# Attention units in another order, negated maxima on GpSimd's DMA queue, and a reordered opening

**Trace summary.** How to read it: one execution, slowest core, us unless ns; L and a number is a source line. 1 busy time by engine, 2 the same in 40 slices (tenths; PEclk the granted TensorE clock), 3 DMA queues, 4 the chain that set the end, 5 groups by cost and what they waited for, 6 DMA issues and landing times. The chain is left out here.

```text
span 886.5 us, 23524 instructions
## 1 busy us (share of the span) xinstructions
PE 711.8 (80%) x9087; PEld 498.5 (56%) x9087; DVE 490.3 (55%) x1110; ACT 410.4 (46%) x593; POOL 402.4 (45%) x638
## 2 busy tenths in 40 slices
PE   5577899999998989995719999951998472999994
PEld 3223545454545455544719999940444371999994
DVE  7864556455555553506574555523599657455552
ACT  2254677767776767781113333312575111333331
POOL 2865252515252425242135666622596413566652
PEclk9797999999999999998558999985899655999997
DMA  6693444434343432003982222204000326222220
GB/s 181 142 208 119 92 137 86 137 73 144 81 142 81 142 75 41 8 3 60 276 151 66 64 66 68 64 19 107 1 0 1 59 37 112 60 65 63 66 62 2
DMA packets 67243, 74.50 MB, mean 84 GB/s; under 512 B 10811, under 2 KB 59581, under 8 KB 65024
## 3 DMA queue, kind: packets, MB, share of 16 engines
q1 hardware_dynamic: 59600, 57.80, 28.2%
q0 software_dynamic: 6240, 14.93, 6.2%
q10 hardware_dynamic: 1296, 0.27, 0.2%
HBM read 40.63 MB, written 32.80 MB: 83 GB/s over the span
## 5 line engine op out<-in xcount | busy, mean ns | idle before, releaser
L487 ACT ACTIVATE prob<-scores 128x768 f32<-128x768 f32 (+1 forms) x192 | 165.1, 882 | 73.6 <-PE scores L620 72.7
L429 POOL TENSOR_SCALAR_AFFINE_SELECT prob<-prob 128x256 f32<-128x256 f32 x256 | 100.5, 408 | 197.2 <-ACT prob L487 195.6
L1155 PE MATMUL ffn_up<-ffn_xTs,ffn_w1c 128*128 128x128 f32 x1248 | 156.5, 279 | 1.0 <-DVE ffn_xTs L1126 1.0
L1155 PEld LDWEIGHTS ffn_up<-ffn_xTs,ffn_w1c 128*128 128x128 f32 x1248 | 149.7, 196 | 1.5 <-issue 1.5
L668 PE MATMUL acc<-prob,vpad 128*32 128x64 f32 (+4 forms) x3072 | 131.2, 298 | 11.4 <-issue 11.4
L1101 ACT ACTIVATE ffn_sa<-ffn_up 128x512 f32<-128x512 f32 x78 | 46.6, 597 | 156.5 <-PE ffn_up L1155 156.5
L591 DVE TENSOR_REDUCE mx<-scores 128x8 f32<-128x1024 f32 x64 | 78.3, 1223 | 70.4 <-PE scores L649 70.4
L1166 PE MATMUL ffn_y_ps<-w2s,ffn_hgT 128*128 x624 | 90.0, 287 | 4.0 <-DVE ffn_hgT L1137 2.0
L1066 POOL DMA_INDIRECT ffn_xt<-ffn_xn_dram,tokens x78 | 76.2, 977 | 36.4 <-issue 23.2
L1166 PEld LDWEIGHTS ffn_y_ps<-w2s,ffn_hgT 128*128 128x128 f32 x624 | 75.6, 191 | 21.6 <-issue 21.5
L1137 DVE TENSOR_TENSOR ffn_hgT<-ffn_up,ffn_sa 128x512 f32<-128x512 f32 x78 | 53.9, 691 | 44.0 <-PE ffn_up L1155 44.0
(11 more groups left out here) (213 smaller groups left out, 1105.3 us busy)
## 6 DMA issues: line engine op xcount, KB each, us to landing
parts_dram<-parts SPq DMA_DIRECT2D x40, 256.0 KB, 2.9
ks<-parts_dram SPq DMA_DIRECT2D x16, 384.0 KB, 4.6
k2s<-parts_dram SPq DMA_DIRECT2D x14, 384.0 KB, 4.7
qs<-parts_dram SPq DMA_DIRECT2D x14, 384.0 KB, 4.6
parts_dram<-parts SPq DMA_DIRECT2D x40, 128.0 KB, 3.0
ffn_xn_dram<-xn SPq DMA_DIRECT2D x8, 516.0 KB, 11.7
ffn_xn_dram<-X SPq DMA_DIRECT2D x8, 512.0 KB, 11.1
w1s<-in_L_ffn_w_dram SPq DMA_DIRECT2D x8, 512.0 KB, 7.4
```

The source lines that it names most:

```text
L429: sel = nc.gpsimd.affine_select(out=m, in_=m, compare_op=ALU.is_ge, fill=0.0, base=0, pattern=[[0, 2], [1, P]], channel_multiplier=-1)
L487: nc.scalar.activation(prob[:, n % RP, a, :].rearrange("p (h n) -> p h n", h=2)[:, :, 0:w], sc[:, slot:slot + 2, 0:w], ACT.Square, bias=1. ...
L1155: mm = nc.tensor.matmul(up[:, s % 2, a, P * k:P * k + P], w1c[:, s % 2, a, P * k:P * k + P], xT[:, s % R, :], start=True, stop=True)
```

**Timings so far.**

| what | value |
|---|---|
| time, median of 3 runs | 894.75 us (890.19 to 895.49) |
| profiled execution | 888.22 us, span 886.5 us |
| TensorE busy | 711.8 us, 80% |
| VectorE busy | 490.3 us, 55% |
| ScalarE busy | 410.4 us, 46% |
| GpSimd busy | 402.4 us, 45% |
| attention ends (last output matmuls) | about 411 us |

**Computes.**

```python
def _L0_attn_a_ref(x, norm_w, Wq, Wk, Wv, Wqf, Wkf, Wout):
    h = rmsnorm(x, norm_w)                       # 16 heads of 8
    q = (h @ Wq).reshape(B, T, N_HEADS, HEAD_DIM)
    k = (h @ Wk).reshape(B, T, N_HEADS, HEAD_DIM)
    v = (h @ Wv).reshape(B, T, N_HEADS, HEAD_DIM)
    q_phi = taylor_feature_map(q @ Wqf)          # [1, x, x_i x_j]
    k_phi = taylor_feature_map(k @ Wkf)
    lin = linear_attention_causal(q_phi, k_phi, v).reshape(B, T, D_MODEL)
    win = sliding_window_attention(q, k, v)      # softmax, window of 64
    out = jnp.concatenate([lin, win], axis=-1) @ Wout
    return x + out

x = x + _L0_attn_a_ref(_layernorm(x), ...)
x = x + _L0_ffn_ref(_layernorm(x), ...)          # 8 experts, the best one
x = x + _L0_attn_b_ref(_layernorm(x), ...)       # RWKV
x = x + _L0_ffn_ref(_layernorm(x), ...)
```

**Modification.** Each batch from the second on takes its local units at places 5, 7, 11 and 15; batch 0 keeps its order. All side jobs stand at places 0 to 7, and batch 0's maxima stand two to a place at places 3 to 6. GpSimd's queue stores and loads the negated maxima, at places 2 and 3 (9 and 10 in batch 0). SyncE loads queries, then keys, then the linear keys of a coming batch, all after the batch's last unit. `acc` has one half for linear and one for local units. In the opening the fill of both key buffers moves from VectorE to ScalarE, the zeroing of the first value buffer from VectorE to GpSimd, and VectorE takes statistics and normalised tokens earlier.

```diff
+def unit_order(b):
+    if b == 0:
+        return list(range(UNITS))
+    local = {5: 0, 7: 1, 11: 2, 15: 3}
+    linear = iter(range(LIN_UNITS))
+    return [LIN_UNITS + local[pos] if pos in local else next(linear) for pos in range(UNITS)]
...
+    first = {0: [("turn", 2, 0)], 1: [("proj", 2, 0), ("proj", 2, 1)], 2: [("proj", 2, 2), ("v", 1, 0)], 7: [("negmax", 0, 0)]}
     for b in range(B):
...
+        later = {0: [("negmax", b, 0), ("turn", b + 2, 0)], 1: [("proj", b + 2, 0), ("proj", b + 2, 1)],
+                 2: [("norm", b - 1, 0), ("norm", b - 1, 1)], 3: [("proj", b + 2, 2)],
+                 4: [("norm", b - 1, 2), ("norm", b - 1, 3)], 5: [("v", b + 1, 0)],
+                 6: [("back", b - 1, 0), ("back", b - 1, 1)], 7: [("out", b - 1, 0)]}
+        for pos, n in enumerate(ORDER[b]):
+            jobs.append(("unit", b, n, 0, 0))
+            if b == 0 and 3 <= pos < 7:
+                jobs.append(("max", 0, 2 * pos - 6, 0, 4))
+            jobs.append(("unit", b, n, 1, 2))
+            if b == 0 and 3 <= pos < 7:
+                jobs.append(("max", 0, 2 * pos - 5, 0, 4))
+            for kind, c, m in (later if b else first).get(pos, []):
+                if c < B:
+                    extra(kind, c, m)
+            if pos >= 8 and b + 1 < B:
+                jobs.append(("max", b + 1, pos - 8, 0, 4))
...
# SyncE
-            load_k2(1)
             load_q(1)
             sp.wait_ge(pads_s, 2)
             load_k(1)
+            sp.wait_ge(q_loaded[1], LOADED)
+            load_k2(1)
             for b in range(B):
-                negmax(b)
...
-                    sp.wait_ge(exped, scores_read(b, NL - 1, 1))
-                    load_k2(b + 2)
                     sp.wait_ge(exped, scores_read(b, NU - 1, 1))
                     load_q(b + 2)
                     load_k(b + 2)
+                    load_k2(b + 2)
...
# GpSimd
             scales(2)
+            pad_values(0)
...
+            def store_negmax(b):
+                pool.wait_ge(split_s, b + 1)
+                nc.gpsimd.dma_start(negmax_dram[b], nm[:, b % 2].rearrange("k c q -> k (c q)")).then_inc(nm_stored[b % 2], 16)
+
+            def load_negmax(b):
+                u = b % 2
+                pool.wait_ge(nm_stored[u], 16 * (b // 2 + 1))
+                rows = negmax_dram[b].rearrange("(h k) (c f q) -> h f c k q", h=2, f=2, q=WIN)
+                for hh in range(2):
+                    lo = HALF * hh + ROWS
+                    for f in range(2):
+                        nc.gpsimd.dma_start(qs[u][lo:lo + PARTS, :, :].rearrange("c m (w f q) -> c f (m w) q", f=2, q=WIN)[:, f],
+                                            rows[hh, f]).then_inc(nm_loaded[u], 16)
+
             for kind, b, n, a, slot in jobs:
+                if kind == "unit" and a == 0 and PLACE[b][n] == (2 if b else 9):
+                    store_negmax(b)
+                if kind == "unit" and a == 0 and PLACE[b][n] == (3 if b else 10):
+                    load_negmax(b)
...
# ScalarE
+            act.wait_ge(one_s, 1)
+            for u in range(2):
+                nc.scalar.activation(ks[u][:], one[:].broadcast_to([P, WIN + NP * T]), ACT.Copy).then_inc(pads_s, 1)
...
# VectorE
-            V.memset(ks[0][:], 1.0).then_inc(pads_s, 1)
             statistics(0)
...
                 if kind == "k2weight":
+                    statistics(2)
                     tokens_in(1)
...
                 if (kind, b, n) == ("proj", 0, 2):
-                    statistics(2)
-                    ch.link(V.memset(vpad[0][:], 0.0))
...
-                if (kind, b, n) == ("proj", 1, 2):
-                    V.memset(ks[1][:], 1.0).then_inc(pads_s, 1)
                     tokens_in(2)
                     statistics(3)
+                if (kind, b, n) == ("proj", 1, 2):
                     statistics(4)
...
# TensorE, unit_sums
-                opens = (0, NL // 2, NL, NL + 2)
-                if n in opens and 4 * b + opens.index(n) >= 2:
-                    pe.wait_ge(copied, 4 * b + opens.index(n) - 1)
+                opens = {0: (b - 1, 0, 1), NL // 2: (b, 0, 0), NL: (b - 1, 1, 1), NL + 2: (b, 1, 0)}
+                if n in opens and opens[n][0] >= 0:
+                    pe.wait_ge(copied, copies(*opens[n])[0])
```

More of the change, by code:

```diff
@@ L115 @@
 SPLIT_K = 16 * len(K_COPIES)
+LIN_UNITS, UNITS = 12, 16
+def unit_order(b):
[4 more added lines that the diff above has]
+    return [LIN_UNITS + local[pos] if pos in local else next(linear) for pos in range(UNITS)]
+ORDER = [unit_order(b) for b in range(B)]
+PLACE = [{n: pos for pos, n in enumerate(order)} for order in ORDER]
 def plan():
-    LIN_UNITS, UNITS = 12, 16
     opening = [("feat", 0, 0, 0), ("kweight", 0, 0, 0), ("turn", 0, 0, 0), ("k2weight", 0, 0, 0), ("proj", 0, 0, 0),
@@ L221, in build_attention @@
         same = sb("same", [P, H])
+        one = sb("one", [P, 1])
         feat = sb("feat", [P, P])
@@ L226, in build_attention @@
         x_in_s, w_in_s, wo_s = [sem(f"x_loaded{g}") for g in range(len(GROUPS))], sem("w_loaded"), sem("wout_loaded")
-        const_s, pads_s, vpad_s, maskq_s = sem("consts"), sem("pads_ready"), both("vpad_zeroed"), sem("maskq_ready")
+        const_s, one_s, pads_s, vpad_s, maskq_s = sem("consts"), sem("one_ready"), sem("pads_ready"), both("vpad_zeroed"), sem("maskq_ready")
         pch, vch = sem("pool_steps"), sem("dve_steps")
@@ L244, in build_attention @@
         pv_s, copied = sem("unit_summed"), sem("sums_copied")
-        pe_go, sp_go = sem("pe_goes"), sem("sp_goes")
+        pe_go, sp_go, pool_go = sem("pe_goes"), sem("sp_goes"), sem("pool_goes")
         block = ctx.enter_context(nc.Block())
@@ L251, in unit_no, with unit_at, copies @@
         def unit_no(b, n):
-            return b * NU + n
+            return b * NU + PLACE[b][n]
+        def unit_at(k):
+            return k // NU, ORDER[k // NU][k % NU]
+        def copies(b, kind, half_no):
+            ends = {(0, 0): NL // 2 - 1, (0, 1): NL - 1, (1, 0): NL + 1, (1, 1): NU - 1}
+            order = sorted(ends, key=lambda kh: PLACE[b][ends[kh]])
+            return 4 * b + order.index((kind, half_no)) + 1, ends[kind, half_no]
         def scores_read(b, n, a):
@@ L313, in load_k2 @@
                 load(b, 1, lambda rows: k2s[u][rows, :, :].rearrange("r h t -> r (h t)"), k2_loaded)
[L315 to L325, removed]
             load_x(0)
@@ L385, in scales @@
                 nc.gpsimd.tensor_tensor(hs[:, part], t1[:, part], half[:, part], ALU.pow).then_inc(scale_s, 1)
+            nc.gpsimd.memset(one[:], 1.0).then_inc(one_s, 1)
             nc.gpsimd.memset(half[:], -0.5)
@@ L396, in _, with pad_values @@
             nc.gpsimd.memset(hT[:, :, 0:WIN], 0.0).then_inc(const_s, 1)
+            def pad_values(u):
+                ch.link(nc.gpsimd.memset(vpad[u][:], 0.0))
+                for s in range(2):
+                    nc.gpsimd.memset(vpad[u][:].rearrange("p w (h s) r -> p (w h) s r", s=2)
+                                     [:, :, s, SUM * s + HD:SUM * s + HD + 1], 1.0).then_inc(vpad_s[u], 1)
             scales(0)
@@ L407, in _ @@
             nc.gpsimd.memset(maskq[:, 0, 0:WIN], NEG).then_inc(maskq_s, 1)
[L408 to L411, removed]
+            pad_values(1)
+            def store_negmax(b):
[10 more added lines that the diff above has]
+                                            rows[hh, f]).then_inc(nm_loaded[u], 16)
             for kind, b, n, a, slot in jobs:
+                if kind == "unit" and a == 0 and PLACE[b][n] == (2 if b else 9):
+                    store_negmax(b)
+                if kind == "unit" and a == 0 and PLACE[b][n] == (3 if b else 10):
+                    load_negmax(b)
                 if kind == "v":
@@ L417, in _ @@
                     if b:
-                        pool.wait_ge(masked_s, masks(b - 1, 5 if b == 1 else 4))
+                        pool.wait_ge(masked_s, masks(b - 1, 2 if b == 1 else 4))
+                        pool.sem_inc(pool_go, 1)
+                        if b >= 2:
+                            pool.wait_ge(resid_s, b)
                     else:
@@ L427, in _ @@
                     for kc, col in LIN[n % len(LIN)]:
-                        m = prob[:, n % RP, a, :].rearrange("p (h n) -> p h n", h=2)[:, :, col:col + P]
+                        m = prob[:, unit_no(b, n) % RP, a, :].rearrange("p (h n) -> p h n", h=2)[:, :, col:col + P]
                         sel = nc.gpsimd.affine_select(out=m, in_=m, compare_op=ALU.is_ge, fill=0.0, base=0,
@@ L486, in _ @@
                         w = max(col + (TPB - kc) * P for kc, col in LIN[n % len(LIN)])
-                        nc.scalar.activation(prob[:, n % RP, a, :].rearrange("p (h n) -> p h n", h=2)[:, :, 0:w],
+                        nc.scalar.activation(prob[:, unit_no(b, n) % RP, a, :].rearrange("p (h n) -> p h n", h=2)[:, :, 0:w],
                                              sc[:, slot:slot + 2, 0:w],
@@ L490, in _ @@
                     else:
```

(40 more changed lines are left out.)

**Forecast.** The prediction took TensorE to bound attention, busy 41.55 of 44 us in a steady batch. Opening minus 10.5, tail minus 1 and later batches plus about 2 us gave 885 us, range 872 to 899.

**After the run.** The kernel now needs 1.5% more time.

The changed kernel took 906.95 us (median of 4 runs, 903.61 to 911.12) against 894.34 us: over all the runs of both a ratio of 1.0154, 95% interval 1.0114 to 1.0194 (of the two medians 1.0141). The forecast was 885 us.

A forecast was written before the change was run, and what follows sets the result against it.

The forecast's parts named there:

- the length of the round trip: Negated maxima in later batches: five issues and two landings, some 9 us against three 2.7 us places; wait 0 to 1 us.
- the clock in the opening: Opening: 3 us added for batch 0's maxima starting behind fewer waits and for the clock of 0.65 in that stretch.
- The opening: Start of attention: fills leave VectorE and tokens come earlier, minus 9 to 12 us, entered in the sum as minus 10.5.
- the stall that the forecast named: Opening: TensorE's 8.01 us stand before batch 2's transposes should go, as about 7 us leave VectorE's queue.
- batch 1's loads: Opening: the faster opening meets these loads sooner, named as counting against the gain, without a size of its own.
- the spread order: Steady attention batches: reordering units keeps every matmul and can win only TensorE's idle time, counted 0 to 1 us a batch.
- The way to slower that was named: Later batches: issues take twice as long, hold back masks; TensorE waits 3 us more in seven batches, about 905 us; slower 0.12.

**Why the prediction was wrong.**

**The main cause.** A batch's first local unit, moved from place 12 to place 5, waits for the negated maxima, whose way through DRAM takes longer than the places in front of it. TensorE stood there in all seven batches after the first, 1.16 to 3.15 us each, 16.5 us in all, and once 7.38 us in batch 0. With the order of units kept and the loads freed of that round trip, by taking an earlier batch's numbers, the ratio to the kernel before went from 1.0154 to 0.9998 (0.9968 to 1.0028); with the local units put back at places 12 to 15 it was 1.0022 (0.999 to 1.0054). These two runs take the wait away in two ways, and either takes away most of the loss: from the turning of tokens in batch 1 to the end of attention the profiled executions took 309.3 us before and 329.9 us after the change, and 312.4 and 313.6 us in these two runs. Of the 3 to 4 us that stay, two thirds are TensorE's busy time (284.85 and 285.66 us against 282.79); what brings them is not shown.

**The step that failed: the length of the round trip.** The forecast set five issues of about 1 us and two landings of up to 3 us, some 9 us, against three places of 2.7 us, and concluded a wait of 0 to 1 us a batch. The sum took the low end of its own terms: with both landings at 3 us they make 11 us, and 11 us against 8.1 us is a wait of 2.9 us, 20 us in seven batches. In batches 1 to 5 the unit's place came later than set, 9.8 us behind the store, but the trip took 11.3 to 12.9 us. The issues were overpriced (0.60 us for the store, 0.66 for each load, 3.3 us in all); the landings, with the masks that GpSimd ran meanwhile, took the other 8.0 to 9.7 us, where the sum had left 4. From the store's issue to the first load's it was 4.0 to 5.5 us (in three of the five batches GpSimd stood waiting for the landing, in the others its masks filled the time), and from the end of the last load's issue to TensorE's start 4.6 to 5.5 us. In batches 6 and 7 the trip was as forecast, 8.9 and 8.6 us, but the places in front of the unit were shorter, 5.9 and 7.4 us, because no batch two ahead is left to be prepared there; TensorE stood 3.03 and 1.16 us.

**Why it was long.** The change also took the negated maxima out of SyncE's queue. There they went out when the loads of queries and keys had landed (the DMA engines were busy 0.08 of 206 to 210 us, where one batch's maxima go out), and the store landed in 1.9 us (median). On a queue of their own they go out while those loads of 384 KB run (0.40 from 196 to 210 us); the store landed in 3.9 us and their loads in 4.9 us. With SyncE's loads cut to 64 columns and its stores held back until the maxima were there, on the same queue and at the same places, they landed in 2.4 and 2.6 us, batches 1 to 5 lost their waits and the ratio was 0.9914; that kernel moves less data, so the landings and the waits show it, not the time. The queue of GpSimd is not the reason: with the maxima on ScalarE's queue, in five of the six batches with loads their loads went out 0.17 to 0.20 us after SyncE's next load, that is, when the load in flight at the store had landed, 2.2 to 5.0 us behind the store. The Trainium skill, "DMA: Bandwidth & Descriptors", section "Queues, rings and completion order", says that each DMA engine goes round-robin between the queue rows that have work, a packet at a time; landings of 3.9 and 4.9 us beside the loads, and 2.4 and 2.6 us with those loads cut, agree with that. That a store landed only when the load in flight had landed is more than this says, and the runs do not show why.

**The clock made it dearer.** The forecast priced the clock in the opening only. From batch 1's turn to the end of attention TensorE was busy 289.87 us, not 282.79, for the same number of recorded matmuls: 7.1 us more. The granted clock was full all through that stage before, and fell to 1.2 GHz in five stretches after. Three stand behind the waits of 2.75, 3.15 and 3.03 us (batches 2, 3 and 6): 0.72 from 161 to 167 us, 0.57 from 209 to 217, 0.57 from 352 to 360. Two stand behind pauses of 2.06 and 1.68 us that the profile puts down to no wait: 0.83 from 236 to 246, 0.84 from 282 to 293. Eight sums matmuls of 512 columns take 1.06 us at the full clock and 1.93 us at half. TensorE's idle time grew by 13.6 us: 16.5 us of waits for the maxima, less 2.9 us by which its other pauses got shorter. The 13.6 and the 7.1 us are the 20.65 us that the profiled pair lost there. How much of the 7.1 us the waits brought about is not shown: no run took the clock alone away, and the two runs without the waits have such stretches too (0.68 from 230 to 235 us with an earlier batch's numbers, 0.67 from 280 to 285 with the units at places 12 to 15).

**The opening, most of it won and then given back.** Minus 9 to 12 us was forecast. TensorE came to batch 0's place 12 at 77.13 us, not 85.07, so 8 us were won, as much as the stall that the forecast named. It did not ask what stands at place 12: batch 0 has the same round trip, started by GpSimd only at place 9, and GpSimd was late. VectorE had the numbers ready at 67.9 us, and the store was issued at 74.34 because masks and the scales of the residual stood in front of it. The wait of 7.38 us and a stretch at half clock (0.50 from 84 to 90 us) left 0.85 us. With local units at 12 to 15 and batch 0's maxima on ScalarE's queue, batch 1's turn came 8.3 us sooner than before, and the whole kernel was 0.35% faster (ratio 0.9965, 0.9935 to 0.9994), or 3 us; by the end of attention all but 0.6 us of the lead was gone in its trace, and why stays open. The forecast did name one thing that the faster opening meets sooner, batch 1's loads, but gave them no number: the scores on batch 1's keys came at 68.2 to 70.2 us in every trace with the new opening, behind waits of 1.3 to 7.2 us for those keys.

**What was right, and what was luck.** The forecast gave the spread order 0 to 1 us a batch; it wins nothing that can be told: a batch is bound by TensorE, and without the waits the ratio was 0.9998. The way to slower that was named, TensorE waiting about 3 us more in each of seven batches, is close to what came (2.4 us in the mean); but not because the issues were slow or held back the masks. And that its 905 us lies so near the measured time is luck: it set 21 us lost against 11 won, where the profiled pair lost 20.65 and won 0.85. GpSimd stood up to 2.59 us a batch for its store in the run with an earlier batch's numbers, and TensorE has no wait for a mask there.

**What to carry to other kernels.**

When a consumer is moved earlier, price the whole chain behind it (ready, issue, landing, second issue, second landing) from the stretch into which it moves, with whatever else the DMA engines carry there; a landing measured when the queue's other transfers had landed is a landing without company. Add up the bounds that you write down: the forecast's own terms, taken at their upper end, held the wait that came. Giving a small transfer a queue of its own takes away the wait in line but also the order that kept large loads out of its way. And a stall won in one stage is won only up to the next wait that does not depend on it: look for that wait before counting the gain.

**What the runs showed of the hardware.**

- A store of 48 KB landed in 1.9 us (median) on SyncE's queue when its loads had landed, in 3.9 us on GpSimd's queue beside loads of 384 KB, in 2.4 us there with those loads cut to 64 columns; loads of 12 KB on GpSimd's queue in 4.9 and 2.6 us.
- From ScalarE's queue such a store landed when the load of 384 KB that was in flight had landed, in five of six batches: 2.2 to 5.0 us, 0.17 to 0.20 us behind SyncE's next issue.
- Issuing these direct transfers took 0.60 us (store) and 0.66 us (load) each on GpSimd, against 0.977 us for an indirect one; the same loads took 0.34 us on SyncE's queue.
- In a stage that keeps TensorE busy, its waits of 2.75, 3.03 and 3.15 us were followed by some microseconds at 1.2 GHz (granted clock 0.72 over 6 us, 0.57 over 8 us twice), and so were pauses of 2.06 and 1.68 us (0.83 over 10 us, 0.84 over 11); waits of 1.16, 1.58, 2.16 and 2.67 us were not (1.00 over the 6 us around each). In the kernel before, a pause of 2.52 us (at 283 us) was not either (1.00). The length of the pause alone does not decide it here.
